# Both halves of a round's projection tile behind the first value product of the round

### What is the reference?

```python
def _L0_conv_ref(x, gamma, beta, w_qkv, b_qkv, w_proj, b_proj):
    b, c = (x.shape[0], x.shape[1])          # (16, 512, 32, 32)
    xf = x.reshape(b, c, -1)
    xn = group_norm(xf, gamma, beta)         # 32 groups
    qkv = jnp.einsum('oc,bct->bot', w_qkv, xn) + b_qkv[None, :, None]
    h = qkv_attention(qkv, NUM_HEADS)
    h = jnp.einsum('oc,bct->bot', w_proj, h) + b_proj[None, :, None]
    return (xn + h).reshape(b, c, *spatial)

def qkv_attention(qkv, num_heads):
    ...
    w = jnp.einsum('bct,bcs->bts', q, k)     # q and k scaled by 64 ** -0.25 each
    w = jax.nn.softmax(w.astype(jnp.float32), axis=-1).astype(w.dtype)
    out = jnp.einsum('bts,bcs->bct', w, v)
```

### Which lines change?

The second part of the round's tile is issued straight behind the first, ahead of the second `score`, and no longer behind the second `weigh`. Nothing else is changed.

```diff
@@ def phase(b, p, vpar, first, last), TensorE
                     elif not start:
                         weigh(before[0], before[1], STEPS - 2, before[2])
                     tile(b, p, r, 0, first, last)
+                    tile(b, p, r, 1, first, last)
                     if norm and r == KT - 2:
                         pe.wait_ge(max_reduced, (g + 2) * STEPS - 1)
                         gn_group_mean(b + 1)
@@
                         weigh(b, p, 2 * r - 1, vpar)
                     elif not start:
                         weigh(before[0], before[1], STEPS - 1, before[2])
-                    tile(b, p, r, 1, first, last)
                     if r == KT - 1 and has_second:
                         max_pass(g + 2, p, 1)
```

### What did one profiled run look like?

The page is one execution under the profiler, slowest core; times in us unless marked ns, Lnnn a source line. Parts: engine busy times, 40 slices in busy tenths (PEclk is TensorE's granted clock), DMA queues, the critical chain, the costliest instruction groups (busy, mean ns, idle before and its releaser), DMA issues.

```text
span 3563.6 us, 93522 instructions
## 1 busy us (share of the span) xinstructions
PE 3444.5 (97%) x37040; PEld 1780.2 (50%) x37040; DVE 2780.2 (78%) x2846; ACT 2503.6 (70%) x2633; POOL 1539.6 (43%) x1026
## 2 busy tenths in 40 slices
PE   5999999999999999999999999999999999999998
PEld 2445555545555455554555455554555545555554
DVE  6877878778787788877787787777877878787775
ACT  2776777767777677776777677676776767767766
POOL 2343536335353443534435254353533526345344
PEclk9999999999999999999999999999999999999999
DMA  2222231232422323213232222223122231241221
GB/s 89 63 52 69 76 84 55 55 83 66 81 62 50 103 53 74 76 34 102 61 69 78 58 76 61 70 75 82 55 58 79 68 82 55 55 97 53 56 78 43
DMA packets 249877, 243.77 MB, mean 68 GB/s; under 512 B 159296, under 2 KB 159296, under 8 KB 249408
## 3 DMA queue, kind: packets, MB, share of 16 engines
q1 hardware_dynamic: 249408, 237.36, 26.5%
HBM read 69.22 MB, written 33.55 MB: 29 GB/s over the span
## 4 chain that ended last, share of the span: by engine, by line
PE 85%; DVE 7%; issue 4%; ACT 3%; POOL 1%; DMA 0%; DVEq 0%; SPq 0%; ACTq 0%; POOLq 0%
PE proj L789 11%; PE proj L790 11%; PE proj L791 11%; PE sc L880 10%; PE sc L881 10%; PE o_acc L895 9%; PE side L860 9%; PE o_acc L903 6%; PE o_acc L897 6%; DVE max_part L646 4%; ACT ph L519 1%; ACT p L512 1%; DVE stats L596 1%; DVE pl L668 1%; POOL pl L372 0%
## 5 line engine op out<-in xcount | busy, mean ns | idle before, releaser
L512 ACT ACTIVATE p<-sc 128x1024 f32<-128x1024 f32 x1024 | 1048.1, 1024 | 816.6 <-PE sc L881 781.3
L372 POOL TENSOR_TENSOR pl<-p,ph 128x1024 f16<-128x1024 f32 x256 | 547.0, 2137 | 1909.4 <-ACT ph L519 1885.6
L646 DVE TENSOR_REDUCE max_part<-side 128x2 f32<-128x1024 f32 x1024 | 1245.5, 1216 | 110.2 <-PE side L860 108.3
L668 DVE TENSOR_TENSOR pl<-p,ph 128x1024 f16<-128x1024 f32 x768 | 1115.9, 1453 | 244.6 <-ACT ph L519 212.3
L519 ACT ACTIVATE ph<-p 128x1024 f16<-128x1024 f32 x1024 | 1081.0, 1056 | 39.4 <-PE o_acc L903 2.8
L880 PE MATMUL sc<-q_cross,k_cross 128*128 128x512 f16 x2048 | 779.8, 381 | 30.0 <-issue 18.4
L881 PE MATMUL sc<-q_main,k_main 65*128 65x512 f16 x2048 | 781.3, 381 | 0.0
L895 PE MATMUL o_acc<-vh,ph 128*128 128x65 f16 x8192 | 640.0, 195 | 0.6 <-ACT ph L519 0.6
L895 PEld LDWEIGHTS o_acc<-vh,ph 128*128 128x128 f16 x8192 | 522.5, 98 | 224.9 <-issue 212.4
L897 PE MATMUL o_acc<-vl,ph 128*128 128x64 f16 x8192 | 632.1, 194 | 0.0
L897 PEld LDWEIGHTS o_acc<-vl,ph 128*128 128x128 f16 x8192 | 532.8, 98 | 2.9
(11 more groups left out here) (83 smaller groups left out, 3400.5 us busy)
## 6 DMA issues: line engine op xcount, KB each, us to landing
x_sb<-x SPq DMA_DIRECT2D x64, 512.0 KB, 6.2
stage<-x SPq DMA_DIRECT2D x120, 256.0 KB, 4.6
y<-stage SPq DMA_DIRECT2D x120, 256.0 KB, 2.0
q_cross<-nat_h SPq DMA_DIRECT2D x128, 128.0 KB, 2.3
q_cross<-nat_l SPq DMA_DIRECT2D x128, 128.0 KB, 2.5
k_cross<-nat_l SPq DMA_DIRECT2D x128, 128.0 KB, 2.4
k_cross<-nat_h SPq DMA_DIRECT2D x128, 128.0 KB, 2.3
q_main<-nat_h SPq DMA_DIRECT2D x128, 128.0 KB, 2.4
```

Source lines behind the costliest of these rows:

```text
L512: nc.scalar.activation(p32[:, s % 2, :, :], sc[:, :, :], ACT.Exp, scale=1.0 / MS).then_inc(exp_done, 1)
L646: nc.vector.tensor_reduce(max_part[:, m // 2, m % 2, :], side[:, :, :], axis=AX.X, op=ALU.max).then_inc(max_reduced, 1)
L668: nc.vector.tensor_tensor(pl[:, s % RING, :, :], p32[:, s % 2, :, :], ph[:, s % RING, :, :], ALU.subtract).then_inc(pl_done, 1)
```

### How long did it take before?

| | |
|---|---|
| median of 3 runs | 3567.37 us (3566.65 to 3567.57) |
| the profiled execution: its time, its span | 3565.37 us, 3563.6 us |
| TensorE matmuls busy | 3444.5 us, 97% of the span |
| VectorE, ScalarE, GpSimd busy | 78%, 70%, 43% |
| chain that ended last | TensorE 85%, VectorE 7%, issue 4%, ScalarE 3% |
| TensorE waits for VectorE's reduction before `max_pass` | 32.2 us in 82 waits |
| TensorE waits for ScalarE's exponential before `score` | 11.5 us in 25 waits |
| mean granted clock of TensorE | 0.996 |

### Did it help?

New time over old: 1.0414, so slower.

The change makes the kernel slower: 3713.82 us (median of 4 runs, 3713.12 to 3716.38) against 3567.01 us before (4 runs), 1.0414 times the time before with a 95% interval of 1.0396 to 1.0432, or 147 us more.

What follows compares the result with a forecast made beforehand. The prediction took TensorE, its matmuls busy 97% of the span, to bound the kernel. It summed 3567 + 60 (score buffer) + 39 (passes of maxima) + 10 (VectorE) to about 3676 us and predicted 3675, 8 chances in 10 between 3640 and 3715.

Steps and rivals of the forecast that it cites:

- The size of that wait: Ordinary rounds with a tile: next scores wait for the single buffer, about 0.14 us each, 428 rounds, 60 us.
- Two passes of maxima close together: Last round of a phase: second pass of maxima waits 0.65 us for the reduction, in 60 phases 39 us.
- The allowance of 10 us: Late VectorE reductions or low parts, above all beside the next image's statistics, may add some 10 us.
- What the prediction said of gains: Long step gives nothing back; the tiles' earlier second parts release ScalarE and VectorE work on which nothing waits.
- The other side: Short step covers the exponential, VectorE's 32.2 us waits before the maxima shrink: about 3560 us; faster by over 0.2%: 0.03.

### Why was the prediction right in its direction and short in its size?

Forecast were 3675 us (3640 to 3715) and slower with a chance of 0.93; measured 3713.82 us, at the upper edge, 147 us more instead of 108.

**The main cause** is that the second step of each round, left without a tile, is shorter than what scores, exponential and the release of the one score buffer take: 2.02 us of TensorE's work against 2.23 us. That is 81 us over the first seven rounds of all phases. A shorter exponential (0.81 instead of 1.02 us) took the distance down to 2.03 us. Given to all steps it left the total as it was (3712.2 us), because it also moved GpSimd's work onto a small VectorE operation in the last rounds, which took 92 us more while the first seven gave back 85; given only to six of the steps that the scores wait for, it brought the changed kernel from 3713.8 to 3656.5 us. With nine matmuls ahead and three behind, the step has 2.67 us of work, and the rounds ahead of the last cost as much as before (0.9 us more in the whole kernel): it is a threshold, not a price of unevenness.

**The size of that wait** is the term that was too small. The prediction took 1.08 us from the scores to the start of the exponential, from one pair of rows near the kernel's end, and got 0.14 us a round, 60 us. It is 1.15 us in nearly two thirds of the second steps, which makes 0.21 us a round, and 1.07 us in nearly a third, before as after. The row used was one of the rarer kind; an extract from the middle of the kernel would have shown the other value.

**Two passes of maxima close together** in the last round were forecast right in kind and in size for one phase: 0.65 us, and the trace has just the 1.71 us from pass to pass that the prediction added up. The number of phases was too large: 60 were counted, for 39 us. Dividing only the last round's tile as before gave back 0.56 to 0.64 us in three of four phases and nothing in the second, where another chain sets the time. Without the loop's standstills that is some 27 us in all.

**The allowance of 10 us** for VectorE and GpSimd was too small and put in the wrong place. It named the statistics of the next image; the larger cost was the end of each image's second phase, where the chain over GpSimd's and VectorE's low parts takes 9.83 us from the scores, before as after. Tile matmuls that stood beside it came to stand in front of it: 1.3 us an image, 16 us in the last rounds alone. Some 7 us more in the last round of each image's first phase, where the statistics are, were not followed up.

**A step that was missing:** the end of the loop's pass. TensorE stands still there with no wait that the profile can name, 18.4 us in 6 times before and 36.7 us after. Its length goes with what stands between the last value product and the last pass of maxima: six matmuls 3.1 and 3.3 us on average (before, and with only the last round's tile divided as before), three 5.3 us, none 6.1 us. That it is tied to the place of those six matmuls is shown. The traces also show what moved. Each time, the DMA engines move one packet of 16 KB that the profile calls an instruction packet, and the first scores follow 1.8 us behind its end (1.77 to 1.85 us, all 12 times before and after). It takes about 1 us in both, but begins 0.5 to 1.0 us behind the last pass of maxima before and 3.6 to 3.9 us behind it after. Before, it begins at about the time of the first packets of the next image's loads (2 MB); after, those have filled the DMA engines ahead of it. That the loads hold it up was not tested, as nothing was run that took them away. And that they are issued 0.8 to 1.0 us ahead of the last pass of maxima after, and 0.3 to 0.5 us before, isn't all of it: with three matmuls there they were issued 0.2 to 0.5 us ahead, about as before, and the standstill was 5.3 us.

Of the 39 us by which the forecast was short, 21 are the size of the exponential's wait and 18 the loop's standstills. The rest of the last rounds cost 49 us, as much as the 39 and 10 us forecast for the two passes and for VectorE and GpSimd, but divided otherwise, some 27 and 22. That these two misses cancel, and the total so came out inside the range, was luck.

**What the prediction said of gains** held: the long step gave nothing back that shows (4.62 us in most rounds, which is the 3.32 us of before and the 1.30 us of the six matmuls). The other side, that the waits before the maxima shrink, did not come; they went from 32.2 to 67.2 us.

### What carries over to other kernels?

Work of the bottleneck engine that stands between two uses of a single buffer also covers the other engine's turn on that buffer. Before moving such work, compare start to start what is left in each gap with the whole turn (here 2.02 us against 2.23), and do that at the ends of phases and loops too, where other chains run. Take the latencies from many rows, not from one. And an experiment that shortens an operation shifts everything behind it: look at the steps, not only at the total, before it counts against a theory.

### What did the runs show of the hardware?

**VectorE beside GpSimd.** The 16-element operation that combines the maxima took 0.19 us, and 2.01 us when, with the exponential over three quarters of the queries, GpSimd's low part (two inputs in SBUF) had started 0.16 us ahead of it; it ended with GpSimd's. VectorE's own low part, 1.20 to 1.23 us alone, took 2.40 us in the kernel after where GpSimd's low part of the normalised input had begun 0.81 us ahead of it, and ended 1.08 us behind GpSimd's end, nearly its whole time alone, while the reduction, which reads PSUM, took 1.20 to 1.23 us beside GpSimd and without it. The Trainium skill, page "SBUF — State Buffer", section "🔬 SBUF: two separate sides", says that the two engines share one pair of ports which is locked for a whole instruction, so that the loser is blocked entirely, and that a VectorE operation with two SBUF inputs takes part in that, against a GpSimd operation that reads SBUF. The trace agrees, even for an operation of 0.19 us.

**The end of a loop's pass.** The granted clock of TensorE and the load of the DMA engines around it, in the kernel before and then after (stretch and its length in us; busy us of PE, PEld, DVE, ACT and POOL, with instructions; granted clock, DMA share, GB/s):

```profile
1167.10:1169.90 2.80, 0.00 (x0) 0.00 (x0) 1.22 (x1) 0.60 (x1) 0.00 (x0) 1.00 0.93 319
1170.10:1171.10 1.00, 0.99 (x6) 0.33 (x6) 0.00 (x0) 0.00 (x0) 0.00 (x0) 1.00 0.91 303
1171.20:1174.40 3.20, 3.20 (x30) 1.90 (x29) 1.90 (x3) 2.08 (x2) 0.00 (x0) 0.50 0.82 287
```

```profile
1205.00:1210.00 5.00, 4.67 (x44) 2.24 (x40) 2.77 (x3) 3.08 (x4) 1.43 (x1) 1.00 0.03 7
1210.60:1216.60 6.00, 0.00 (x0) 0.00 (x0) 2.02 (x2) 0.66 (x2) 0.00 (x0) 0.72 0.83 287
1216.70:1219.70 3.00, 2.99 (x18) 1.17 (x19) 1.45 (x3) 0.97 (x1) 0.00 (x0) 0.50 1.05 235
```

TensorE stands still for 3 us before and 6 us after, and in both the DMA engines are 83 to 93% busy. Before, the clock is still full at the first scores behind the standstill and at 0.50 for 3.2 us from 1 us behind them. After, it falls during the standstill, and the first scores behind it run at 0.50, the level of 1.2 GHz: 0.61 us each instead of 0.38. The DMA queues in the standstill, before, and then after in two stretches, the packets ahead of the instruction packet and with it (packets, MB, share of 16 engines):

```profile
q1 hardware_dynamic: 66, 0.27, 77.4%
q8 instruction: 1, 0.02, 5.5%
```

```profile
q1 hardware_dynamic: 293, 1.08, 82.0%
q14 instruction: 2, 0.02, 2.3%
```

```profile
q1 hardware_dynamic: 51, 0.20, 57.8%
q8 instruction: 1, 0.02, 5.4%
```

They are 1167.1 to 1168.4, 1210.2 to 1213.9 and 1213.9 to 1215.0 us; the packet on queue 8 is the one that the first scores follow 1.8 us behind. After, over 1 MB goes through the DMA engines between the last pass of maxima and that packet; before, in this end of a pass, nothing does. The Trainium skill, page "Runtime: NRT & Kernel Launch", section "🔬 Instruction fetch mechanics", says that a taken branch whose target isn't held has to fetch it by DMA before the engine goes on. The trace agrees, if the packet on queue 8 is TensorE's, which is inferred here from the fixed distance of 1.8 us.
